# Attention scores in TensorE tiles of 64 by 64, a new order of calls, and filler products before the first scores

**Profile.** The page is one execution under the profiler, slowest core; times in us unless marked ns, Lnnn a source line. Parts: engine busy times, 40 slices in busy tenths (PEclk is TensorE's granted clock), DMA queues, the critical chain, the costliest instruction groups (busy, mean ns, idle before and its releaser), DMA issues.

```text
span 300.9 us, 7077 instructions; the slowest of 8 cores (300.0 to 300.9 us)
## 1 busy us (share of the span) xinstructions
PE 267.2 (89%) x2048; PEld 171.3 (57%) x2048; DVE 270.7 (90%) x680; ACT 265.4 (88%) x802; POOL 256.1 (85%) x297
## 2 busy tenths in 40 slices
PE   0294389988999999999999999999999999999874
PEld 0173136646556565566865665677556667665453
DVE  6679998999999999999499999996999999999972
ACT  2369879999999999999999999999898978999981
POOL 4102599999998999899999999999999999999950
PEclk9999559999999999999999999999999999999998
DMA  6740325373363325403074352433632633210000
GB/s 148 164 102 9 71 54 114 74 168 89 79 138 75 73 47 130 113 4 80 10 167 109 73 122 59 102 84 87 147 72 56 136 81 71 65 47 2 20 1 17
DMA packets 14410, 24.53 MB, mean 82 GB/s; under 512 B 3892, under 2 KB 7860, under 8 KB 14372
## 3 DMA queue, kind: packets, MB, share of 16 engines
q1 hardware_dynamic: 14036, 24.03, 35.0%
q0 software_dynamic: 192, 0.02, 0.1%
q10 hardware_dynamic: 144, 0.03, 0.0%
HBM read 2.58 MB, written 0.52 MB: 10 GB/s over the span
## 4 chain that ended last, share of the span: by engine, by line
DVE 29%; POOL 24%; PE 22%; issue 13%; ACT 7%; SPq 3%; DMA 1%; POOLq 0%; DVEq 0%; ACTq 0%
POOL rot L268 8%; POOL prod_k L258 7%; POOL scaled L2367 6%; DVE merged L1673 5%; DVE neg_max L1681 4%; PE p_sum L603 4%; DVE prod_q L1661 4%; PE p_alt L603 4%; PE p_misc L646 3%; DVE probs L1711 2%; PE p_qk L571 2%; SPq L322 2%; PE p_pt L624 2%; PE p_pt L635 2%; DVE probs L1710 1%
## 5 line engine op out<-in xcount | busy, mean ns | idle before, releaser
L258 POOL TENSOR_TENSOR prod_k<-kept_k,pair_cs 128x1024 f32<-128x1024 f32 x30 | 71.0, 2367 | 0.5 <-POOL rot L268 0.5
L2367 POOL TENSOR_SCALAR scaled<-exp,recip,wslot 128x128 f32<-128x128 f32 (+1 forms) x128 | 62.8, 504 | 8.2 <-DVE recip L1689 7.5
L1681 DVE TENSOR_REDUCE neg_max<-merged 128x4 f32<-128x1024 f32 x64 | 59.7, 946 | 0.7
L603 PE MATMUL p_sum<-rot 64*128 64x512 f32 (+1 forms) x256 | 54.9, 527 | 2.9 <-DVE rot L268 1.4
L603 PE MATMUL p_alt<-rot 64*128 64x512 f32 (+1 forms) x256 | 54.1, 520 | 0.4 <-DVE merged L1673 0.3
L268 POOL TENSOR_TENSOR rot<-prod_q 128x512 f32<-128x512 f32 x32 | 41.9, 1309 | 3.8 <-DVE prod_q L1661 3.8
L1661 DVE TENSOR_TENSOR prod_q<-p_qk,pair_cs 128x1024 f32<-128x1024 f32 x32 | 38.9, 1215 | 1.4 <-issue 1.1
L268 POOL TENSOR_TENSOR rot<-prod_k 128x512 f32<-128x512 f32 x31 | 39.6, 1277 | 0.6
L1673 DVE TENSOR_TENSOR merged<-p_sum,later 128x512 f32<-128x512 f32 x48 | 32.7, 682 | 4.8 <-ACT later L1101 4.7
L624 PE MATMUL p_pt<-ident,probs 128*128 128x128 f32 x192 | 33.4, 283 | 3.7 <-DVE yT L1653 1.9
L1127 ACT ACTIVATE probsT<-p_pt 128x384 f32<-128x384 f32 x64 | 31.7, 495 | 4.7 <-PE p_pt L624 4.5
(11 more groups left out here) (196 smaller groups left out, 593.7 us busy)
## 6 DMA issues: line engine op xcount, KB each, us to landing
pair_cs<-cs SPq DMA_DIRECT2D x124, 128.0 KB, 2.4
kept_k<-both_k SPq DMA_DIRECT2D x32, 128.0 KB, 2.3
pair_code<-code SPq DMA_DIRECT2D x64, 8.0 KB
wq_sb<-in_L_attn_wq_dram SPq DMA_DIRECT2D x1, 512.0 KB, 6.4
wo_sb<-in_L_attn_wo_dram SPq DMA_DIRECT2D x1, 512.0 KB, 6.6
out_dram<-x_res SPq DMA_DIRECT2D x4, 128.0 KB, 2.0
x_res<-in_L_attn_x_dram SPq DMA_DIRECT2D x1, 384.0 KB, 7.1
freqs_bf<-shape_constants SPq DMA_DIRECT2D x1, 240.0 KB, 5.8
```

Source lines behind the costliest of these rows:

```text
L258: tt(prod_k[:, :, :].rearrange("p c (s i) -> p c s i", s=2), kept_k[:, kv % 2].rearrange("p c (o i) -> p c o i", o=1).broadcast_to([128, 2 ...
L603: mm(spots(h, n), rot[rows(h), r, 0, q:q + 128], keys(rot[rows(h), r, 1]), start=(n == 0), stop=False)
L1681: nc.vector.tensor_reduce(neg_max[:, m, to], merged[:, m, cols].rearrange("p (a j) -> p a j", a=4), AX.X, ALU.max, negate=True).then_inc(m ...
L2367: ts(scaled[:, r, cols], exp0[:, r, cols], recip0[:, r, n:n + 1], wslot[:, b, n, g, 0:1], ALU.mult, ALU.mult).then_inc(scaled_made, 1)
```

**Old kernel.**

| | before |
|---|---|
| time, median of 3 runs | 303.17 us |
| profiled execution, slowest core | 300.9 us from the first to the last instruction |
| spans of the eight cores | 300.0 to 300.9 us |
| mean granted clock, both dies | 0.969 and 0.970 |
| TensorE busy | 267.2 us (89%), 2048 records |
| TensorE weight loads | 171.3 us (57%), 2048 records |
| VectorE busy | 270.7 us (90%) |
| ScalarE busy | 265.4 us (88%) |
| GpSimd busy | 256.1 us (85%) |

**Reference program.**

```python
xn = layernorm(x)                                   # x: 32 x 256 x 128
q = (xn @ wq) -> 16 heads of 64;  k, v = xn @ wk, xn @ wv -> 4 heads, each used by 4 query heads
logits = (xn @ wr) -> (B, 16, N, 4); each token takes its top 2 of 4 nodes, weights by softmax
member = one_hot(top 2 nodes).sum() > 0
pos = cumsum(member) - member                       # position within the node
for n in range(4):
    qr, kr = rope(q, pos[n]), rope(k, pos[n])
    scores = qr @ kr.T * 64 ** -0.5
    scores = where(causal & member[n] of the key, scores, -1e9)
    outs.append(softmax(scores) @ v)
y = sum over the two chosen nodes of weight * outs[node]
result = x + y @ wo + ffn(xn)                       # ffn: 64 units with 16 inner values each
```

**Change tried.** The score products of a part are cut from 128 queries to two halves of 64, so that a tile is 64 by 64; of the rotated products, those halves of a block that the causal bar hides altogether are left out, and codes and masks come ahead of the rotated products. The first block's tokens stand with their halves exchanged on the partitions, which changes the loads, the stores, the code constants and the constant that counts positions. Constant bf16 products of 512 columns (`warm`) stand in TensorE's list up to the first scores. The order of calls is new on every engine.

```diff
@@ -31,7 +31,7 @@
 PARTS = 3
 HC = INNER // 2
 HALF = 64
-C_ID, C_SMALL, C_FREQ, C_MASK = 0, 128, 256, 896
+C_ID, C_SMALL, C_FREQ, C_MASK = 0, 128, 320, 960
 C_BLOCK = C_MASK + 160
 C_COLS = C_BLOCK + 2 * N
 
@@ -47,14 +47,16 @@
         c[:len(values), at:at + values.shape[1] // 2] = np.ascontiguousarray(top).view(np.uint32).view(np.float32)
 
     within = row % HALF
-    pack(C_SMALL, np.concatenate([row == col, row < col], axis=1).astype(np.float32))
+    turned_row, turned_col = (row + HALF) % 128, (col + HALF) % 128
+    pack(C_SMALL, np.concatenate([row == col, turned_row < turned_col, row < col], axis=1).astype(np.float32))
     rows = np.concatenate([col == within, col == within + HALF], axis=1).astype(np.float32)
     later = np.where(within < col[:, 0:HALF], np.float32(-BIG), np.float32(0.0))
     pack(C_MASK, np.concatenate([rows, later], axis=1))
     block = np.zeros((2, 2, 2, N), np.float32)
     for n in range(NB):
-        block[n, 0, :, 128 * n:128 * n + HALF] = 1.0
-        block[n, 1, :, 128 * n + HALF:128 * n + 128] = -BIG
+        early, late = (128 * n + HALF * (n == 0), 128 * n + HALF * (n == 1))
+        block[n, 0, :, early:early + HALF] = 1.0
+        block[n, 1, :, late:late + HALF] = -BIG
     pack(C_BLOCK, block.reshape(2, 4 * N))
...
@@ -87,8 +89,8 @@
 
 
         ident = sb("ident", [128, 128])[:, :]
-        small_bf = sb("small_bf", [128, 256], bf16)
-        ident_bf, before_bf = small_bf[:, 0:128], small_bf[:, 128:256]
+        small_bf = sb("small_bf", [128, 384], bf16)
+        ident_bf, before_bf = small_bf[:, 0:128], (small_bf[:, 128:256], small_bf[:, 256:384])
         ones_bf = sb("ones_bf", [128, 128], bf16)
         masks_bf = sb("masks_bf", [128, 320], bf16)
...
@@ -230,8 +232,8 @@
         WEIGHT_LOADS = 3 + 2
         INNER_LOADS = 3 * 2
 
-        x_tok = x.rearrange("b (n p) e -> p b n e", p=128)
-        out_tok = out.rearrange("b (n p) e -> p b n e", p=128)
+        halves_of = lambda v: [v.rearrange("b (q i) e -> i b q e", i=HALF)[:, :, quarters] for quarters in (slice(1, 3), slice(0, 4, 3))]
+        x_tok, out_tok = halves_of(x), halves_of(out)
 
...
@@ -284,7 +286,8 @@
             def store(b):
 
                 sp.wait_ge(out_read, b + 1)
-                sp.dma_start(out_tok[:, b:b + 1], x_res[:, b:b + 1]).then_inc(stored, 16)
+                for h in range(2 if b < B - 1 else 1):
+                    sp.dma_start(out_tok[h][:, b:b + 1], x_res[HALF * h:HALF * h + HALF, b:b + 1]).then_inc(stored, 16)
 
             def spread_k(b, kv):
...
@@ -324,13 +327,14 @@
             def load_inputs():
                 col = lambda v: v.rearrange("(m o) -> m o", o=1)
                 halves = (slice(0, HALF), slice(HALF, 128))
-                sp.dma_start(x_res[:, 0:1], x_tok[:, 0:1]).then_inc(x_in[0], 16)
+                sp.dma_start(x_res[0:HALF, 0:1], x_tok[0][:, 0:1]).then_inc(x_in[0], 16)
                 sp.dma_start(ident, consts[:, C_ID:C_SMALL]).then_inc(ident_in, 16)
                 sp.dma_start(small_bf[:, :].bitcast(fp32), consts[:, C_SMALL:C_FREQ]).then_inc(small_in, 16)
                 sp.dma_start(wk_in, wk).then_inc(wk_landed, 16)
                 sp.dma_start(freqs_bf[:, :].bitcast(fp32), consts[0:PARTS * 2 * NH, C_FREQ:C_MASK]).then_inc(freqs_in, 16)
                 sp.dma_start(wq_sb[:, :], wq).then_inc(wq_landed, 16)
-                sp.dma_start(x_res[:, 1:B], x_tok[:, 1:B]).then_inc(x_in[1], 16)
+                for n in range(NB):
+                    sp.dma_start(x_res[0:HALF, 1:B, n], x_tok[0][:, 1:B, n]).then_inc(x_in[1], 16)
                 sp.dma_start(wv_sb[:, :], wv).then_inc(wv_landed, 16)
                 for half, rows in enumerate(halves):
...
@@ -504,9 +508,9 @@
                 counts = to[:, 0:ND * NB * NH * len(seqs)].rearrange("p (d a) -> p d a", d=ND)
                 for n, b in enumerate(seqs):
                     first_block, second_block = (counts[:, :, NH * (NB * n + blk):NH * (NB * n + blk) + NH] for blk in range(NB))
-                    mm(first_block, before_bf, m(NB * b), start=True, stop=True)
+                    mm(first_block, before_bf[0], m(NB * b), start=True, stop=True)
                     mm(second_block, ones_bf[:, :], m(NB * b), start=True, stop=False)
-                    last = mm(second_block, before_bf, m(NB * b + 1), start=False, stop=True)
+                    last = mm(second_block, before_bf[1], m(NB * b + 1), start=False, stop=True)
                 last.then_inc(pos_mm, 1)
 
             def codes(nb, par):
...
@@ -565,8 +569,10 @@
                 H, kv = b * HP + hp, hp // 2
                 if H == 0:
                     pe.wait_ge(weights_made, 5)
-                pe.wait_ge(k_kept, 2 * b + kv // 2 + 1)
-                wait(pe, q_prod, H if hp % 4 else 0)
+                if hp % 4:
+                    pe.wait_ge(q_prod, H)
+                else:
+                    pe.wait_ge(k_kept, 2 * b + kv // 2 + 1)
                 for n, weights in enumerate((wq_sb, wq_turn)):
                     last = mm(p_qk[:, N * n:N * n + N], weights[:, 128 * hp:128 * hp + 128], xnT[:, b], start=True, stop=True)
...
@@ -589,27 +595,54 @@
                     pe.wait_ge(blocks_in, 32)
                     pe.wait_ge(frac_made, NG)
                 if part == 0:
+                    pe.wait_ge(rot_made, 2 * H + 2)
                     landed, value = placed(b, hp, code_in)
                     pe.wait_ge(landed, value)
-                    pe.wait_ge(rot_made, 2 * H + 2)
                 wait(pe, scores_merged, 3 * H + part - 1)
                 bank = (p_sum, p_alt)[(hp + part) % 2]
                 queries = (256 * part + 128,) if part < 2 else (0, 256)
+                halves = (0, 1) if part < 2 else (1, 0)
                 rows = lambda h: slice(HALF * h, HALF * h + HALF)
-                spots = lambda h, n: bank[:, h, :] if part < 2 else bank[:, h, :].rearrange("p (t s j) -> p t s j", t=2, s=2)[:, :, n]
-                keys = lambda v: v if part < 2 else v.rearrange("p (t j) -> p t j", t=2)[:, :, 0:128]
-                for n, q in enumerate(queries):
+                seen = lambda half: slice(HALF * (half == 1 and part == 2), 128 * (2 if part < 2 else 1) - HALF * (half == 0 and part < 2))
+
+                def spots(h, half, n):
+
+                    of = bank[rows(half), h, :]
+                    return of.rearrange("p (t j) -> p t j", t=2) if part < 2 else of.rearrange("p (t s j) -> p t s j", t=2, s=2)[:, :, n]
+
+                def keys(v):
+
+                    return v.rearrange("p (t j) -> p t j", t=2)[:, :, 0:256 if part < 2 else 128]
+
+                def of_codes(half):
+
+                    for n, q in enumerate(queries):
+                        for h in range(2):
+                            mm(spots(h, half, n), pair_code[rows(h), r, 0, q + HALF * half:q + HALF * half + HALF], keys(pair_code[rows(h), r, 1]),
+                               start=(n == 0), stop=False)
+
+                def own(half):
+
                     for h in range(2):
-                        mm(spots(h, n), rot[rows(h), r, 0, q:q + 128], keys(rot[rows(h), r, 1]), start=(n == 0), stop=False)
-                for n, q in enumerate(queries):
-                    for h in range(2):
-                        mm(spots(h, n), pair_code[rows(h), r, 0, q:q + 128], keys(pair_code[rows(h), r, 1]), start=False, stop=False)
-                own = lambda h: (bank[:, h, :].rearrange("p (t j) -> p t j", t=2)[:, :, 128:256] if part < 2
-                                 else bank[:, h, :].rearrange("p (n j) -> p n j", n=4))
-                for n in range(2):
-                    for h in range(2):
-                        last = mm(own(h)[:, :, HALF * n:HALF * n + HALF], rows_bf[rows(h), n], later_bf[rows(h)].broadcast_to([HALF, own(h).shape[1], HALF]),
-                                  start=False, stop=(n == 1))
+                        of = bank[rows(half), h, :]
+                        square = of.rearrange("p (t j) -> p t j", t=2)[:, :, 128:256] if part < 2 else of.rearrange("p (n j) -> p n j", n=4)
+                        mm(square[:, :, rows(half)], rows_bf[rows(h), half, rows(half)], later_bf[rows(h)].broadcast_to([HALF, square.shape[1], HALF]),
+                           start=False, stop=False)
+
+                def of_rotated(half):
+
+                    for n, q in enumerate(queries):
+                        for h in range(2):
+                            last = mm(spots(h, half, n)[:, :, seen(half)], rot[rows(h), r, 0, q + HALF * half:q + HALF * half + HALF],
+                                      keys(rot[rows(h), r, 1])[:, :, seen(half)], start=False, stop=(n == len(queries) - 1))
+                    return last
+
+                for half in halves:
+                    of_codes(half)
+                for half in halves:
+                    own(half)
+                for half in halves:
+                    last = of_rotated(half)
                 last.then_inc(scores_mm, 1)
 
```

(190 more changed lines are left out.)

1100 lines of the change are left out of this document (545 added, 555 removed).

**After the run.** The kernel now needs 1.3% more time.

The changed kernel takes 306.84 us (median of 4 runs, 305.94 to 307.73); the kernel before took 303.06 us beside it. The ratio is 1.0126, with a 95% interval of 1.0112 to 1.0140: slower by 3.8 us, where 297.5 us was forecast. Times and ratios from here on leave out executions in which the cores of one die ran several per cent longer at a lower clock.

What follows compares the result with a forecast made beforehand. TensorE was taken as fullest from 90 to 270 us, with GpSimd the nearest second bound, leaving 5.4 us. The sum was 303.2 - 2.7 (start clock) - 1.0 (moved VectorE calls) - 2.0 (steady part) = 297.5 us, range 292.5 to 302.0 us.

Steps and rivals of the forecast that it cites:

- the sum: Whole kernel: 303.2 - 2.7 - 1.0 - 2.0 = 297.5 us, from start, moved VectorE calls and steady part; nothing after 290 us.
- two score parts at full clock bring 2.7 us: Start, 30 to 45 us: if fillers hold the clock up, two score parts take 2.7 us rather than 5.4.
- the forecast's 2.72 us: Start: the spacing read between the beginnings of the first two score parts in the kernel before.
- the 1 us for VectorE's moved calls: Start: VectorE calls moved behind the first rotated sums, such as the bias and some routing steps, bring an estimated 1 us.
- 2 us from the steady part: Steady part: TensorE's relief gains 2 us, after GpSimd's limit and the chained ScalarE and VectorE take their share.
- GpSimd's 5.4 us of slack: 90 to 270 us: GpSimd, the nearest second bound with unchanged operations, leaves 5.4 us and stops TensorE's gain there.
- the 9 us that were estimated: Steady part: TensorE relieved by near 3 of 60 us, 9 us in 180, through fewer streamed columns.
- a sixth fewer columns of the rotated products: Steady part: 1280 instead of 1536 columns per pair of heads; a sixth off 17 to 20 us of each 60.
- The rival step: Score products: poor overlap adds 0.1 us per pair, 3.2 us over 32 pairs, giving 306.4 us; chance of slower 0.11.
- 44 products per pair of heads overlapping poorly: Score products: 44 instead of 28, each with its own weight load, cost 3.2 us on a full TensorE; slower 0.11.

**Why the prediction was wrong.**

The forecast was 297.5 us; the kernel takes 306.84 us, 1.0126 times the 303.06 us of before (1.0112 to 1.0140).

**Main causes.** Two parts of the change cost time, and they nearly add. The first is the layout of the transfers: input and output in half-height transfers over two queues, with 32 KB more of constants. With whole transfers put back into the changed kernel it took 304.76 us (ratio 1.0057), so this part costs 2.1 us; with the old products in both, the pair is 1.0042 and 0.9969, 2.2 us. The second is the score products in tiles of 64 by 64: with the old products put back alone the changed kernel took 304.23 us (1.0042), so the tiles cost 2.5 us; with whole transfers in both, the pair is 1.0057 and 0.9969, 2.7 us. All four pairs of intervals lie apart. Without both parts, the new order and the fillers gave 302.18 us (0.9969, interval 0.9949 to 0.9989), a gain of 0.9 us.

**Term left out: the loads.** The diff's two queues and half-height transfers were in no term of the sum, which put their cost at nothing without a reason. VectorE's statistics of the first sequence began at 3.28 to 3.35 us on every core before and at 3.45 to 3.92 us after; those of the other sequences at 11.6 to 11.7 us before and 12.5 to 15.3 us after; the key weights took 8.04 us on the slowest core and held up ScalarE's list. GpSimd was idle for 28.9 us of the first 45 us (mean of eight cores), and for 26.9 us with whole transfers. The last store in halves is another 0.5 us: the span ended 2.8 us after VectorE's last operation instead of 2.2 to 2.3 us. Half-height transfers, the second queue and the added constants weren't tried one by one. In the order of before, with the tiles in both, the transfers in halves cost less, 1.0082 against 1.0069, inside the intervals. The Trainium skill says in DMA: Bandwidth & Descriptors, section Issuing engines are not separate DMA queues, that transfers issued by different engines run on the same 16 DMA engines and interleave, so that a second issuing engine saves only the time of issuing. This case agrees in that the second queue brought nothing forward: the second statistics on core 0 began at 13.29 us, where one queue and whole transfers gave 11.57 us before and 11.78 us in the changed kernel.

**Step that failed: two score parts at full clock bring 2.7 us.** The clock was held, on four of eight cores even without the fillers, and the scores did come earlier: the first two parts began 0.95 us apart instead of 2.48 us (1.29 us with the old products; the forecast's 2.72 us counted the second part from a later row of the chain), and on most cores the first began near 38.4 us instead of 40.35 us. None of it reached the end. GpSimd decides when the kernel ends, with 256.1 us of work in both kernels, and not the first scores. With whole transfers and the old products the first scores began at 36.0 to 37.5 us, nearly 4 us earlier than before, and GpSimd had still been idle for 28.3 us by 90 us, where it had been 28.2 us. Without the fillers the changed kernel took 306.81 us, the same. So the 2.7 us, and with them the 1 us for VectorE's moved calls, were time gained ahead of a point that doesn't set the end.

**Step that failed: 2 us from the steady part.** The sum gave TensorE's relief to the other engines until GpSimd's 5.4 us of slack ran out. TensorE was relieved by 9.6 us of 180, near the 9 us that were estimated, and GpSimd was busy for 174.9 us there after 174.6 us before: next to nothing passed on. The bound was named rightly and the gain behind it was still counted. Of the two parts in it, the new order and the old products made GpSimd idle for 3.4 us from 90 to 270 us instead of 5.1 us, and the tiles took 1.0 us of that back, 1.2 us with the transfers in halves. The size of the relief was luck in part. It was worked out from a sixth fewer columns of the rotated products, but with all of these columns computed again, in tiles in the order of before, TensorE was busy for 174.2 us (mean of eight cores), and without them for 174.1 us, where it had been 178.9 us before. With the exchanged halves leaving them out brought 1.2 us more.

**Not seen: what the tiles do to the engines that wait.** The tiles relieve TensorE and make GpSimd wait longer. In the new order it waits between 90 and 270 us for the transfer of the copied keys: 3.5 us in the changed kernel, 2.3 us with the old products, and nothing before the change (means of eight cores). Why that transfer comes later behind less work on TensorE isn't known. Besides, single cores run dry: with the tiles alone in the kernel before, one core of the profile ended at 304.7 us while five ended at 299.2 to 300.4 us. On it TensorE stood for 2.1 us at 84 us and for 1.9 us at 108 us, and each time its clock was near 0.57 for 4 us. Over all profiles, with the hidden halves left out 14 of 48 cores (six kernels) show a clock below 1.00 between 60 and 270 us, with all columns computed none of 40 (five kernels, the one before among them); but in other executions with the hidden halves computed again in tiles five of 72 cores have a mean clock of 0.963 to 0.966, below the 0.968 that was the least before. In the new order with the fillers such a core has about 1 us more of GpSimd idle from 45 to 90 us, 2.1 to 3.1 us instead of 1.4 to 1.6 us. The Trainium skill says in TensorE: Matmul & The Clock Gate, section HAM oscillation — how this bites in real kernels, that waits for transfers between bursts of products can put the clock back to its lower level, so that the next burst starts slow. The rows here show the same for a wait that ended with a VectorE product: 0.04 us busy of 2 us, then a clock of 0.58. But the falls are only a part of the tiles' cost. They cost the typical core, too, 1.8 us (303.0 against 301.2 us) or 2.3 us with whole transfers; and in the changed kernel without fillers the two slowest cores, at 305.0 us, had no fall. With the hidden halves computed again in tiles the kernel took 303.93 us (1.0034) instead of 305.70 us (1.0069), with intervals that overlap, so it is open whether the left-out columns or the tiles themselves cost the more. Why VectorE's start was late on that one core isn't known either.

**The rival step.** The strongest way to slower was said to be 44 products per pair of heads overlapping poorly. The tiles did cost time and the reason given was another: with 44 products TensorE's busy time fell.

**Range.** 292.5 to 302.0 us rested on a typical core's trace. The spread between cores, 0.9 us before, was taken as given; but the typical core by itself is 2.4 us later.

**What to carry to other kernels.**

When an engine that the change leaves alone is busy for 97% of the long stretch, count what the change does to that engine's idle time stretch by stretch, and credit the relief of another engine only where a wait of the busy one ends with it. Here scores that came 4 us earlier left its idle time up to 90 us as it was, and TensorE's lighter load went with a longer wait for the keys. On many cores the time is the slowest core's, so a change that lets an engine run dry, or that makes first loads land unevenly, is paid at that core; look at the median core of all executions beside it, as a single profile can show five good cores by chance. Changes that come bundled are best priced one by one: here an order of calls that with its fillers was worth 0.9 us was hidden under a layout of the transfers and a tile shape that cost 2.1 and 2.5 us.

**What the runs showed of the hardware that was not expected.**

With the tiles TensorE had less to do, stood idle at times, and its clock fell after it: on one core of the kernel before with tiles 2.1 us of idleness was followed by 4 us near a clock of 0.57, and 1.9 us by another 4 us. From 90 to 150 us GpSimd did 3.4 us less there than on core 0 of the same execution (54.3 and 57.7 us).

The granted clock in the profile says 1.00 from the start, but the records of the first filler products, 512 columns each, take 606 to 635 ns up to 2.8 us on every core, and all 24 fillers from 29.9 to 34.8 us on core 5 take 379 ns. The 11 fillers that open core 5's list take 4.06 us together, 369 ns each, and the 24 later ones 5.34 us, 222 ns each. So the first ran slower than that column says.

Half-height transfers over two queues moved the same bytes of input and landed up to 3.7 us later (15.34 against 11.6 us for the work that waits for them, the key weights' share in it), differently on each core. With ScalarE copying the tokens ahead of the key weights it was still 12.6 to 13.3 us.
